# Attention's keys and values stored first and its queries made during the first gathers; GATv2's loop features added batch by batch

## The chip, the cores and the metric

One core of one Trainium2 chip. The metric is the device time of one launch in microseconds (us). PE is the matrix engine (TensorE), DVE VectorE, ACT ScalarE, POOL GpSimd, SP the queue that issues most transfers. Every view counts time from the first instruction of the profiled execution.

## The reference

A graph of 3125 nodes and 53125 edges (sorted by destination, loops among them) goes through four pre-norm residual layers. Cut to what matters here:

```python
h = jnp.maximum(_layernorm(x, axis=-1), 0.0)
x = x + gat_gat(h)          # two GATConv layers, 4 heads
h = jnp.maximum(_layernorm(x, axis=-1), 0.0)
x = x + gcn(h)
h = jnp.maximum(_layernorm(x, axis=-1), 0.0)
# GATv2: loop_attr = mean of a node's edge_attr; score = att . leaky(xl[src] + xr[dst] + eattr @ We)
x = x + gatv2_graphnorm(h)
h = jnp.maximum(_layernorm(x, axis=-1), 0.0)
# attention over edges, 8 heads of 16:
q = (h @ Wq.T + bq).reshape(n, D_HEAD, NUM_HEADS) * scaling
k = (h @ Wk.T + bk).reshape(n, D_HEAD, NUM_HEADS)
v = (h @ Wv.T + bv).reshape(n, D_HEAD, NUM_HEADS)
scores = jnp.einsum('edh,edh->eh', q[rows], k[cols])
# softmax over each destination's edges, then sum of attn * v[cols], then @ Wo.T + bo
```

## The kernel before

The kernel runs five passes over the edges: GAT1, GAT2, GCN, GATV2 and ATTN (the attention). A pass walks 416 tiles of 128 edges in 26 groups of 16 tiles; a group is worked off in four quarters of four tiles. Between two passes stands a node stage: 25 rows of nodes per partition in seven batches (`NB` = 7: six of four rows, the last of one).

**A node stage** (`to_next`, once on each engine) adds the residual, takes the layer norm (DVE, ACT), transposes the normalized rows (PE, `turn_hidden`), copies them out (ACT, `hidden`), multiplies them by the weights of the next layer (PE, `table`) and adds the bias while it copies them out of PSUM (DVE, `table`). `TF` is the number of columns of such a product and `TPART` how many node rows share one PSUM bank; two banks alternate. For the attention one product of 384 columns gives key, value and query at once. SP stores each batch into `gather_table` (in HBM), from which edges gather their source's row, and into a window table, from which a quarter loads the 42 destination rows that it touches.

**The gathers** are 416 indirect transfers per pass, issued by POOL one after the other (`gathers`, L660) into `gathered_rows`, a ring for 32 tiles. They start when all of the pass's table is stored. From the 33rd on, the gather of quarter u of group g waits until DVE has read the same quarter of group g-2 (`messages`, L1552).

**The windows** of the pass (`load_windows` on SP, L575 and L592 for the attention) start when the window table is stored in full.

**A group of a pass**: PE makes the destination's rows of each edge by a one-hot product (`edge_features`, L843 in GATV2, L848 in ATTN); DVE makes the scores (L1590 to L1609; L1600 and L1609 in ATTN); PE turns them (L884); DVE, PE and ACT take the running maximum and the exponentials; DVE multiplies weights and gathered rows (`messages`); PE sums them by destination (L868, L872).

**The queries** of the attention are kept in HBM as three bf16 parts that sum to the f32 value (`query_parts_table`). Of each batch ACT makes the first part (`first_part`, L1282), POOL the rest (`less_first`, L733), ACT the second part (`second_part`, L1288), POOL the third (`third_part`, L740), and SP stores them (`store_query`, L495). The parts lie in `q_parts`, two buffers in `edge_attr_ring`; the first part of batch b waits until the store of batch b-2 has landed. POOL also adds the output bias to x (`add_bias`, L694) in the same loop, and starts the attention's gathers only behind it.

**GATv2's loop features** (what a node's own loop edge adds to the score) begin with `xl + xr` of each node: one POOL instruction over all 25 rows (L720), behind the last table row. PE multiplies the mean edge attributes by `We` (L1048); DVE adds the two (L1484) and makes the loop scores (L1492 to L1495). PE starts the pass's edge features when DVE has added the last batch; the gathers of GATV2 stand behind L720 on POOL.

## Time and profile before

| what | value |
|---|---|
| median of 3 runs | 3053.13 us (3049.49 to 3055.58) |
| profiled execution, own time | 3051.41 us |
| its span, first to last instruction | 3049.5 us |
| PE / DVE / ACT / POOL busy | 71% / 52% / 16% / 68% |
| mean granted TensorE clock | 0.548 of full speed |

The span is 1.9 us shorter than the execution's own time. In a timeline a row is: start in us, duration in us, engine, line, operation, what is written <- what is read, shape, number of instructions merged; in brackets the idle time of the engine before it and what ended that.

### The profile page before, as it was taken

The numbers are of one execution on the slowest core, as the hardware profiler recorded it, in microseconds if no ns is written. First come the engines' busy times: TensorE is split into PE (matmuls) and PEld (weight loads), VectorE is DVE, ScalarE is ACT, GpSimd is POOL, SyncE is SP. The second block draws the span as 40 slices with busy tenths as digits, with TensorE's granted clock in tenths as the row PEclk, the third lists the DMA queues.
The fourth block names the chain that finished last, engine by engine and source line by source line (L and its number), as shares of the span: only waits on it lengthen the run. The fifth ranks groups of instructions, "written<-read, shape, count | busy, mean of one in ns | idle before, by whom it ended". The sixth has DMA issues, their size and how long they took to land. (4 is left out here: it accounts for less than half of the span.)

```text
span 3049.5 us, 56482 instructions
## 1 busy us (share of the span) xinstructions
PE 2159.7 (71%) x15263; PEld 1856.1 (61%) x15263; DVE 1589.2 (52%) x5021; ACT 483.9 (16%) x1269; POOL 2081.1 (68%) x2150
## 2 busy tenths in 40 slices
PE   2777778748777785777777756767777546677767
PEld 2666666637666674566666655766667425556656
DVE  5444444434444445121222168888888546777775
ACT  3221222112221222122222120000000320000000
POOL 3777777467777774777777637777777167777772
PEclk7555555555555555555555566666666565555555
DMA  3222222122222221444444323334343045555552
GB/s 118 55 54 54 54 54 54 31 55 54 55 54 54 54 54 32 126 123 118 119 123 125 103 84 110 114 109 120 107 116 106 0 158 151 154 157 154 153 152 73
DMA packets 189879, 285.32 MB, mean 94 GB/s; under 512 B 78814, under 2 KB 117341, under 8 KB 189548
## 3 DMA queue, kind: packets, MB, share of 16 engines
q0 software_dynamic: 73216, 165.41, 21.2%
q1 hardware_dynamic: 101196, 96.69, 10.6%
q10 hardware_dynamic: 15392, 22.38, 2.3%
q8 instruction: 27, 0.44, 0.1%
q14 instruction: 48, 0.39, 0.0%
HBM read 245.88 MB, written 38.38 MB: 93 GB/s over the span
## 5 line engine op out<-in xcount | busy, mean ns | idle before, releaser
L660 POOL DMA_INDIRECT gathered_rows<-gather_table,src_index x2080 | 1990.6, 957 | 716.6 <-issue 615.4
L868 PE MATMUL bank<-one_hot,messages 128*128 128x42 f32 x3328 | 756.7, 404 | 29.2 <-DVE acc L1572 14.0
L868 PEld LDWEIGHTS bank<-one_hot,messages 128*128 128x128 f32 x3328 | 704.5, 313 | 75.0 <-DVE acc L1572 50.4
L872 PE MATMUL bank<-one_hot,weights_and_max 128*9 128x42 f32 x3328 | 291.4, 262 | 0.0
L1552 DVE TENSOR_TENSOR messages<-gathered_rows,bank 128x512 f32<-128x512 f32 x416 | 270.8, 671 | 26.0 <-ACT weights_and_max L1199 24.8
L884 PE MATMUL bank<-constants,scores 128*64 128x128 f32 (+1 forms) x104 | 42.2, 406 | 335.8 <-DVE scores L1609 222.2
L1195 ACT ACTIVATE chunk_weights<-diff 64x129 f32<-64x129 f32 (+1 forms) x104 | 32.5, 312 | 1430.0 <-DVE diff L1698 1430.0
L1621 DVE TENSOR_TENSOR scores_sum<-bank,gathered_rows 128x64 f32<-128x64 f32 x52 | 13.3, 256 | 468.1 <-DMA gathered_rows<-gather_table,src_index 463.3
L973 PEld LDWEIGHTS bank<-one_hot,gathered_rows 128*128 128x128 f32 x832 | 186.1, 329 | 112.7 <-issue 83.2
L973 PE MATMUL bank<-one_hot,gathered_rows 128*128 128x42 f32 x832 | 197.8, 418 | 72.3 <-DMA gathered_rows<-gather_table,src_index 67.3
L872 PEld LDWEIGHTS bank<-one_hot,weights_and_max 128*9 128x9 f32 x3328 | 210.0, 123 | 32.7
L884 PEld LDWEIGHTS bank<-constants,scores 128*64 128x64 f32 (+1 forms) x104 | 14.7, 142 | 352.3 <-issue 352.3
L1773 DVE TENSOR_TENSOR acc<-acc,bank 128x42 f32 x104 | 20.7, 199 | 390.8 <-PE bank L979 390.8
L1609 DVE TENSOR_REDUCE scores<-edge_features 128x16 f32<-128x512 f32 (+1 forms) x208 | 178.6, 869 | 0.9
L1572 DVE TENSOR_TENSOR acc<-acc,bank 128x42 f32 x416 | 80.8, 194 | 172.5 <-PE bank L872 168.7
L958 PE MATMUL bank<-constants,one_hot 128*42 128x128 f32 x416 | 107.9, 415 | 72.8 <-DVE one_hot L1523 49.6
L808 PE MATMUL bank<-identity,one_hot 128*42 128x128 bf16 x832 | 116.8, 307 | 57.6 <-DVE one_hot L1523 57.6
L1181 ACT ACTIVATE one_hot_t<-bank 42x512 bf16<-42x512 bf16 x208 | 121.8, 587 | 117.2 <-PE bank L808 115.6
L1224 ACT ACTIVATE edge_features<-bank 42x512 f32<-42x512 f32 x104 | 61.4, 590 | 414.2 <-PE bank L958 414.2
L839 PEld LDWEIGHTS bank<-window_rows,one_hot_t 42*128 42x128 bf16 x2496 | 81.9, 102 | 73.4 <-issue 56.3
L839 PE MATMUL bank<-window_rows,one_hot_t 42*128 42x4 bf16 x2496 | 99.0, 164 | 34.0 <-ACT one_hot_t L1181 27.0
L890 PE MATMUL bank<-constants,running_max 64*1 64x64 f32 (+1 forms) x104 | 30.1, 289 | 129.5 <-DVE tile_max L1639 129.5
(205 smaller groups left out, 3047.5 us busy)
## 6 DMA issues: line engine op xcount, KB each, us to landing
gathered_rows<-gather_table,src_index POOLq DMA_INDIRECT x2080
one_hot<-one_hots_kept SPq DMA_DIRECT2D x52, 336.0 KB, 3.1
edge_attr_ring<-in_edge_attr_dram SPq DMA_DIRECT2D x26, 512.0 KB
one_hot_t<-one_hots_t_kept_bf SPq DMA_DIRECT2D x312, 42.0 KB
one_hots_t_kept<-edge_features ACTq DMA_DIRECT2D x104, 84.0 KB
one_hots_kept<-one_hot ACTq DMA_DIRECT2D x26, 336.0 KB, 2.5
one_hot_t<-in_edge_attr_t_dram SPq DMA_DIRECT2D x52, 128.0 KB
edge_attr_ring<-in_edge_attr_t_dram SPq DMA_DIRECT2D x52, 128.0 KB, 2.6
```

Source lines behind the costliest of these rows:

```text
L660: g.indirect_dma_start(vring[:, par * GT + k, 0:ROWF[q]], None, gtab[q][:, :], bass.IndirectOffsetOnAxis(ap=idx_all[:, gr * GT + k:gr * GT ...
L808: last = tr(p_oht[q][t % 2][0:W, j * P:(j + 1) * P], oh[:, gr.par * GT + 4 * t + j, 0:W], ident_b[:, :])
L839: last = mm(p_score[:, 4 * k:4 * k + 4], ohT_b[:W, t % 2, e], win_b[:W, gr.par * GT + n, 4 * part:4 * part + 4], start=part == 0, stop=par ...
L868: mm(sums_of(path, u, j, ZR)[0], msg[:, u % 2, j, :], ones[j], start=j == 0 or path is WIDE, stop=j == QT - 1 or path is WIDE)
L872: last = mm(sums_of(path, u, j, ZR)[1], wm[:, gr.par, k, :], ones[j], start=j == 0 or path is WIDE, stop=j == QT - 1 or path is WIDE)
L958: last = tr((b_oht, b_feat)[u % 2][0:W, j * P:(j + 1) * P], oh_sums[:, gr.par * GT + QT * u + j, :], ident)
L973: mm(sums_of(path, u, j, ED)[0], vring[:, gr.par * GT + QT * u + j, 0:D], oh_gcn[:, u % 2, j * P:j * P + W], start=j == 0 or path is WIDE, ...
L1181: func(ohT_b[:W, t % 2, :] if q in (GAT1, GAT2) else turned(path, q, t)[:W, :], p_oht[q][t % 2][:W, :], ACT.Copy).then_inc(oh_copied.sem, 1)
L1224: func(tq_sb[:W, u % 2, :], (b_oht, b_feat)[u % 2][:W, :], ACT.Copy).then_inc(bare_copied.sem, 1)
L1552: v.tensor_tensor(o, rows, w, ALU.mult).then_inc(msg_made.sem, 1)
L1572: v.tensor_tensor(aw, aw, sa, ALU.add).then_inc(added.sem, 1)
L1609: last = v.tensor_reduce(s_sb[:, 0:TH].rearrange("p (h k) -> p k h", k=GT)[:, QT * t:QT * (t + 1), :], parts, AX_X, ALU.add)
```

## The change

The attention's table holds keys and values only (256 columns, two node rows to a bank). SP stores all seven batches of it first. Behind the tables PE multiplies the same transposed rows by the query weights (25 products of 128 columns), DVE adds the bias and makes the two differences of the three-part split that POOL made before, ACT makes the first two parts behind its node stage, and four buffers hold the parts (two in `edge_attr_ring`, one in `messages`, one in `one_hot`), each with its own signal of its store. POOL keeps `add_bias` and then goes to the gathers, which wait for the stored keys and values only; the windows wait for the stored queries. In GATV2 the sum `xl + xr` is made in seven instructions, each as soon as its batch of the table is there, and DVE waits for it batch by batch.

```diff
-TF = {GAT1: 136, GAT2: 136, GCN: 128, GATV2: 256, ATTN: 384}
+TF = {GAT1: 136, GAT2: 136, GCN: 128, GATV2: 256, ATTN: 256}
...
-TPART = {GAT1: 3, GAT2: 3, GCN: 4, GATV2: 2, ATTN: 1}
+TPART = {GAT1: 3, GAT2: 3, GCN: 4, GATV2: 2, ATTN: 2}
...
-        q_parts = [ering[:, n, 0:6 * D].bitcast(BF16).rearrange("p (i s f) -> p i s f", i=TB, s=3) for n in range(2)]
+        q_parts = [mem.bitcast(BF16).rearrange("p (i s f) -> p i s f", i=TB, s=3) for mem in (
+            ering[:, 0, 0:6 * D], ering[:, 1, 0:6 * D], msg[:, :, :, :].rearrange("p a b c -> p (a b c)")[:, 0:6 * D],
+            oh_mem[:, 0:6 * D])]
...
-                            elif b > 0:
-                                store_query(b - 1)
...
-                    if q == ATTN and path is NARROW:
-                        store_query(NB - 1)
+                    for b in range(NB if q == ATTN else 0):
+                        if path is NARROW:
+                            store_query(b)
...
-                    sp.wait_ge(win_stored.sem, win_stored.at(q + 1, 0))
+                    if q == ATTN and path is NARROW:
+                        for n in range(4):
+                            sp.wait_ge(q_out[n].sem, q_out[n].at(q + 1, 0))
...
-            pool.wait_ge(tab_made.sem, tab_made.at(GATV2, PARTS[GATV2]))
-            g.tensor_tensor(loop_feat, hrow[:, :, 0:D], xr_rows, ALU.add).then_inc(loop_sum.sem, 1)
-            pool.wait_ge(loop_sum.sem, loop_sum.at(GATV2, 1))
+            for b in range(NB):
+                pool.wait_ge(tab_made.sem, tab_made.at(GATV2, parts_of(GATV2, b)[-1] + 1))
+                g.tensor_tensor(loop_feat[:, rows_of(b), :], hrow[:, rows_of(b), 0:D], xr_rows[:, rows_of(b), :],
+                                ALU.add).then_inc(loop_sum.sem, 1)
+            pool.wait_ge(loop_sum.sem, loop_sum.at(GATV2, NB))
...
-            for b in range(NB + 1):
-                if b < NB:
-                    pool.wait_ge(hn_made.sem, hn_made.at(ATTN, b + 1))
-                    add_bias(ATTN, b, R_O)
-                    less_first(b)
-                if b >= 1:
-                    third_part(b - 1)
+            for b in range(NB):
+                pool.wait_ge(hn_made.sem, hn_made.at(ATTN, b + 1))
+                add_bias(ATTN, b, R_O)
             gathers(ATTN)
...
+                def queries():
+
+                    for b in range(NB):
+                        if some(b - 3):
+                            pe.wait_ge(q_made.sem, q_made.at(ATTN, b - 3))
+                        for j, i in enumerate(batch(b)):
+                            last = mm(b_acc[b % 4][:, j * P:(j + 1) * P], hT_of[ATTN][:, i, :], wt(W_Q), start=True, stop=True)
+                        last.then_inc(q_mm.sem, 1)
+                    pe.wait_ge(q_made.sem, q_made.at(ATTN, NB))
...
-                    if some(b - 1):
-                        if path is NARROW:
-                            act.wait_ge(win_stored.sem, win_stored.at(ATTN, 16 * (b - 1)))
...
+                    act.wait_ge(q_made.sem, q_made.at(ATTN, b + 1))
+                    if b >= 4:
+                        act.wait_ge(q_out[b % 4].sem, q_out[b % 4].at(ATTN, 16 * (b // 4)))
...
+                    for b in range(NB + 2):
+                        if b < NB:
+                            query_rows(b)
+                        if path is NARROW and 1 <= b < NB + 1:
+                            less_first(b - 1)
+                        if path is NARROW and b >= 2:
+                            third_part(b - 2)
...
-                    dve.wait_ge(loop_sum.sem, loop_sum.at(q, 1))
                     for b in range(NB + 1):
                         if b < NB:
+                            dve.wait_ge(loop_sum.sem, loop_sum.at(q, b + 1))
                             dve.wait_ge(loop_mm.sem, loop_mm.at(q, b + 1))
...
                 to_next(GATV2, ATTN)
+                queries()
                 clear(ATTN)
```

On POOL, from the end of the GCN pass to the attention's first gathers (L660 before and L670 after are the gathers, L720 and L731 the sum of the loop features, L694 and L704 `add_bias`, L733 `less_first`). Before:

```order
L716 MEMSET one_hot_t 32x1024
L717 MEMSET edge_attr_ring 32x2x512
L720 TENSOR_TENSOR acc<-node_rows,gathered_rows 128x3200
L660 DMA gathered_rows<-gather_table,src_index 128x128 x416
L674 TENSOR_TENSOR node_rows<-node_rows,node_coefficients 128x4x128 x6
L674 TENSOR_TENSOR node_rows<-node_rows,node_coefficients 128x128
L726 MEMSET acc 128x3328
L727 MEMSET zacc 9x3328
L694 TENSOR_TENSOR x<-x,bias_rows 128x512
L733 TENSOR_TENSOR edge_features<-eacc,edge_attr_ring 128x512
L694 TENSOR_TENSOR x<-x,bias_rows 128x512
```

After:

```order
L726 MEMSET one_hot_t 32x1024
L727 MEMSET edge_attr_ring 32x2x512
L731 TENSOR_TENSOR acc<-node_rows,gathered_rows 128x512 x6
L731 TENSOR_TENSOR acc<-node_rows,gathered_rows 128x128
L670 DMA gathered_rows<-gather_table,src_index 128x128 x416
L684 TENSOR_TENSOR node_rows<-node_rows,node_coefficients 128x4x128 x6
L684 TENSOR_TENSOR node_rows<-node_rows,node_coefficients 128x128
L738 MEMSET acc 128x3328
L739 MEMSET zacc 9x3328
L704 TENSOR_TENSOR x<-x,bias_rows 128x512 x6
L704 TENSOR_TENSOR x<-x,bias_rows 128x128
L670 DMA gathered_rows<-gather_table,src_index 128x256 x416
```

The one sum of 3200 elements per partition became six of 512 and one of 128, and nothing of the query split is left between `add_bias` and the attention's gathers.

On SP, the attention's stores and the first loads of its pass. Before (L492 the gather table, L495 the query parts, L575 the first one-hots of the pass):

```order
L492 DMA gather_table<-gathered_rows 128x1024 x2
L495 DMA query_parts_table<-edge_attr_ring 128x1536
L492 DMA gather_table<-gathered_rows 128x1024
L495 DMA query_parts_table<-edge_attr_ring 128x1536
L492 DMA gather_table<-gathered_rows 128x256
L495 DMA query_parts_table<-edge_attr_ring 128x1536
L495 DMA query_parts_table<-edge_attr_ring 128x384
L536 TENSOR_LOAD quarter_edges
L537 ISA
L575 DMA one_hot_t<-one_hots_t_kept_bf 42x512 x3
```

(the pair of L492 and L495 stands four times in a row there, of which one is shown). After (L497 the gather table, L504 the query parts):

```order
L497 DMA gather_table<-gathered_rows 128x1024 x6
L497 DMA gather_table<-gathered_rows 128x256
L504 DMA query_parts_table<-edge_attr_ring 128x1536 x2
L504 DMA query_parts_table<-messages 128x1536
L504 DMA query_parts_table<-one_hot 128x1536
L504 DMA query_parts_table<-edge_attr_ring 128x1536 x2
L504 DMA query_parts_table<-messages 128x384
L542 TENSOR_LOAD quarter_edges
```

The stores of keys and values stand together and ahead of every store of a query batch.

On DVE, from the last table rows to the first instructions of the attention's pass. Before (L1455 keys and values, L1457 queries, of one node row each):

```order
L1455 TENSOR_TENSOR gathered_rows<-bank,bias_rows 128x256
L1457 TENSOR_TENSOR eacc<-bank,bias_rows 128x128
L1505 MEMSET carry_in 1x136
L1645 CAST row_pen_by_head<-row_pen 1x136
L1648 CAST back_pen_by_head<-back_pen_reversed 1x128
```

After (L1459 keys and values of two node rows, L1473 `query_rows`, L1482 `less_first`, L1488 `third_part`):

```order
L1459 TENSOR_TENSOR gathered_rows<-bank,bias_rows 128x512 x6
L1459 TENSOR_TENSOR gathered_rows<-bank,bias_rows 128x256
L1473 TENSOR_TENSOR eacc<-bank,bias_rows 128x512 x2
L1482 TENSOR_TENSOR edge_features<-eacc,edge_attr_ring 128x512
L1473 TENSOR_TENSOR eacc<-bank,bias_rows 128x512
L1482 TENSOR_TENSOR edge_features<-eacc,edge_attr_ring 128x512
L1488 TENSOR_TENSOR edge_attr_ring<-edge_features,edge_attr_ring 128x4x128
```

The three steps of a query batch now stand on DVE behind all table rows, staggered by one batch each.

## Rows read from the trace of the kernel before

**Rows 1.** The first line of the page.
```profile
span 3049.5 us, 56482 instructions
```

**Rows 2.** Waits of all engines in the attention's pass, 2484 to 3030 us.
```profile
DVE edge_features L1600 <- DMA gathered_rows<-gather_table,src_index: 65.3, 32, 4.2
...
POOL gathered_rows L660 <- DVE messages L1552: 4.9, 16, 0.3
```

**Rows 3.** Waits of POOL in GATV2's pass, 1808 to 2390 us.
```profile
POOL gathered_rows L660 <- DVE messages L1552: 31.9, 25, 4.0
```

**Rows 4.** Timeline where GATV2's node stage ends and its pass begins.
```profile
1799.67 8.00 PE L1048 MATMUL bank<-w_edge,eacc 64*128 64x128 f32 x32 [0.58 <-DVE gathered_rows L1457]
1799.76 6.99 POOL L720 TENSOR_TENSOR acc<-node_rows,gathered_rows 128x3200 f32<-128x3200 f32 x1 [17.68 <-DVE gathered_rows L1457]
...
1806.79 2.16 DVE L1484 SCALAR_TENSOR_TENSOR acc<-bank,norm,acc 128x128 f32<-128x128 f32 x8 [7.17 <-POOL acc L720]
1807.03 0.96 POOL L660 DMA_INDIRECT gathered_rows<-gather_table,src_index  x1 [0.27 <-POOL acc L720]
```

**Rows 5.** Timeline of GATV2's tables: products of 256 columns, and the last copies of ACT.
```profile
1772.18 3.78 PE L791 MATMUL bank<-weights,gathered_rows 128*128 128x256 f32 x8 [5.30 <-ACT gathered_rows L1139]
...
1792.15 0.60 ACT L1139 ACTIVATE gathered_rows<-bank 128x512 f32<-128x512 f32 x1 [2.01 <-PE bank L772]
...
1795.27 0.60 ACT L1139 ACTIVATE gathered_rows<-bank 128x512 f32<-128x512 f32 x1 [2.52 <-PE bank L772]
```

**Rows 6.** Timeline of the attention's tables: first product of 384 columns, second copy.
```profile
2435.44 5.36 PE L791 MATMUL bank<-weights,node_rows 128*128 128x384 f32 x8 [2.35 <-ACT node_rows L1139]
...
2441.27 0.60 ACT L1139 ACTIVATE node_rows<-bank 128x512 f32<-128x512 f32 x1 [4.16 <-PE bank L772]
```

**Rows 7.** Busy PE, PEld, DVE, ACT, POOL by stretch; then granted clock, DMA share, GB/s.
```profile
2435.00:2440.00 5.00, 4.56 (x7) 2.42 (x8) 1.70 (x6) 2.11 (x6) 0.00 (x0) 0.50 0.00 2
2440.00:2453.00 13.00, 10.84 (x38) 5.41 (x37) 8.61 (x37) 7.72 (x18) 6.11 (x6) 0.98 0.38 151
```

**Rows 8.** The chain that ended last, 2330 to 2480 us: a batch of queries.
```profile
2452.07 0.64 ACT edge_attr_ring L1282
...
2455.08 2.33 DMA query_parts_table<-edge_attr_ring
2457.49 0.64 ACT edge_attr_ring L1282
```

**Rows 9.** Timeline from the attention's first gather to its first messages, and the last gather.
```profile
2474.64 1.53 POOL L740 TENSOR_TENSOR edge_attr_ring<-edge_features,edge_attr_ring 128x512 bf16<-128x512 f32 x2
2476.32 0.99 POOL L660 DMA_INDIRECT gathered_rows<-gather_table,src_index  x1
...
2479.12 1.21 SPq L575 DMA_DIRECT2D one_hot_t<-one_hots_t_kept_bf  x3
...
2492.19 0.58 PE L848 MATMUL bank<-window_rows,one_hot_t 126*128 126x128 bf16 x4 [2.19 <-DMA window_rows<-query_parts_table]
...
2498.21 0.69 DVE L1600 SCALAR_TENSOR_TENSOR edge_features<-bank,gathered_rows 128x512 f32<-128x512 f32 x1 [2.41 <-DMA gathered_rows<-gather_table,src_index]
...
2508.36 1.28 DVE L1552 TENSOR_TENSOR messages<-gathered_rows,bank 128x512 f32<-128x512 f32 x2 [1.28 <-ACT weights_and_max L1199]
...
2996.14 0.95 POOL L660 DMA_INDIRECT gathered_rows<-gather_table,src_index  x1 [0.30 <-issue]
```

**Rows 10.** Issues of transfers, 2435 to 2480 us: count, size, us to landing.
```profile
gather_table<-gathered_rows SPq DMA_DIRECT2D x6, 512.0 KB, 3.3
...
gather_table<-gathered_rows SPq DMA_DIRECT2D x1, 128.0 KB, 2.3
```

**Rows 11.** Group of the gathers, 1800 to 2400 us: count, busy, mean ns, idle.
```profile
L660 POOL DMA_INDIRECT gathered_rows<-gather_table,src_index x416 | 402.2, 967 | 151.1 <-issue 119.0 <-DVE messages L1552 31.9 <-POOL acc L720 0.3
```

**Rows 12.** The same group of POOL in 2470 to 3000 us.
```profile
L660 POOL DMA_INDIRECT gathered_rows<-gather_table,src_index x416 | 394.3, 948 | 126.6 <-issue 121.6 <-DVE messages L1552 4.9
```

**Rows 13.** Timeline of PE in the last node stage: products of 128 columns.
```profile
3034.87 1.06 PE L1038 MATMUL bank<-weights,gathered_rows 128*128 128x128 f32 x8
```

84 lines of the change are left out of this document (50 added, 34 removed).

## The prediction

> **What bounds the kernel now.** I read the waits of POOL in the two passes that the change touches, then the chain that ended last and the timeline over the two node stages ahead of them. The span is 3049.5 us [rows 1]; the profiled execution took 3051.4, the median of the runs is 3053.1. The two passes have different limits. In the attention POOL runs unhindered: first gather at 2476.32, last at 2996.14, 415 steps in 519.8 us, so 1.25 us a gather and 20.0 a group [rows 9]. Messages end its waits 16 times, for 4.9 us in all, which is no more than the 0.3 us that lies between any two gathers, while DVE waits 65.3 us for gathered rows [rows 2]. Whatever moves the first gather there moves the end, as long as nobody else falls behind. In GATV2 it is the other way round: POOL waits 31.9 us for DVE's messages [rows 3], and the pass begins when the loop features are done. Of both passes, then, the start is what can be won: in the attention the start of the gathers, in GATV2 the start of DVE's chain.
>
> **GATV2, what is removed.** The tables are finished at 1799.67, when PE goes on to the loop products. DVE could add the first of them soon, but waits 7.17 us for POOL's sum of 6.99 us, which ends at 1806.75; only then do DVE (1806.79) and the gathers (1807.03) go on [rows 4]. After the change six of the seven adds lie under the 12 and more us of the later batches; an add of four rows costs 6.99 x 4/25 = 1.1 us against 3.12 us per batch (1792.15 to 1795.27 [rows 5]), so POOL keeps up. The last, of one row, ends near 1800.1. What is late next on DVE is PE: 32 instructions of L1048 in 8.00 us, 0.25 each; a batch has eight, so batches 0 and 1 are there at 1801.7 and 1803.7 [rows 4]. Before, DVE took both in one piece of 2.16 us, ending at 1808.95. After, the second ends at 1803.7 + 1.1 = 1804.8. Each later batch costs DVE more than PE's 2.0 us (four instructions like these, 1.1 us, and three more of 128x512), so DVE runs through from there: **4.1 us earlier**. Both ends for it: 2.0 (if POOL's small adds carry extra cost and each delays the layer norm beside it) and 5.1 (as if batch 0 alone counted). The gathers start at about 1802.4, once the last table store has landed, 4.6 us earlier; POOL has slack in this pass, so the 4.1 of DVE is what reaches the end of GATV2.
>
> **Attention, the tables.** The node stage is unchanged up to PE's first table product at 2435.44. Eight instructions of 384 columns took 5.36 us there [rows 6], at a granted clock of 0.50 [rows 7]; GATV2's eight of 256 columns took 3.78 at the same level [rows 5]. Then 1.1 us of transposes, and ACT's second copy begins at about 2440.3 instead of 2441.27 [rows 6]. From there the clock was 0.98 [rows 7] and I take GATV2's cycle of 3.12 us per batch, which has the same 256 columns and the same steps on PE and ACT; four cycles lead to 2452.8, and from such a copy to the end of the last table row it took 1799.67 - 1795.27 = 4.4 us [rows 4, 5]. The last keys and values are made at 2457.2. SP's store of one row landed 2.3 us after issue, one of four rows 3.3 [rows 10]; with the large one just ahead I take 2.8: stored at 2460.0, first gather at **2460.3 instead of 2476.32, 16.0 us earlier**. POOL itself is free by then (`add_bias` has only the normalized rows to wait for). If the clock rises one batch later, the stage loses about 1.6 us; if the last store lands at once behind its 2.3, it wins 0.5.
>
> **Attention, the queries.** This was the stage's chain: a batch took 2457.49 - 2452.07 = 5.4 us, because the next first part waited for a store (2.33 us in the chain) to free one of two buffers [rows 8]. After the change the queries begin behind the tables, and the gathers cover them; what they can still delay are the windows, and through them the first messages. PE: 1.06 us for eight instructions of 128 columns [rows 13], so the first batch is there at 2458.3. DVE then has seven batches of three steps. Two DVE instructions of 128x512 take 1.28 us, so one costs 0.61 in a row [rows 9]: 18 x 0.61 + 3 x 0.25 = 11.7 us. I add 0.8 for the ends and 0.5 for ACT's waits for the stores of batches 0 to 2 (2.5 us each, with a lap of four batches of 1.85 us: hardly a wait). The last part is made at 2471.3. Before, it was made at 2476.2 and SP's first window load was issued at 2479.12, 2.9 later [rows 9]; now at 2474.2. Before, the first message was made at 2508.36 + 0.67 = 2509.0, 29.9 us behind that load. Of these, DVE stood waiting for a gather until 2498.21, though PE's last product was ready at 2492.8 [rows 9]: 5.4 us that the earlier gathers take away. So 24.5 us: first message at 2498.7. POOL needs it for its 33rd gather at 2460.3 + 32 x 1.25 = 2500.3. **The cover holds by 1.6 us**: the full 16.0 reaches the end. It is gone if the last part comes later than 2472.9; each us beyond costs one. The second group catches up, since DVE waits for gathers in nearly every group (65.3 us in 32 waits [rows 2]).
>
> **A rule against the change.** In GATV2's pass, where DVE runs many large instructions with both inputs in SBUF, a gather takes 967 ns on average [rows 11]; in the attention's 948 [rows 12]. So the two subtractions per batch that now run on DVE while POOL gathers should cost it next to nothing: 14 of them at the whole difference of a group, (967 - 948) x 16 = 0.3 us, are under 5 us even if each costs as much as a whole group's. The Trainium skill (SBUF — State Buffer, "Who interferes with whom") says: "A DVE instruction with two SBUF inputs contends with a GpSimd instruction that reads SBUF". If a gather counts as such a reader (it reads its indices there), each subtraction would hold POOL for its whole length. The same section infers that making descriptors needs the write side only; the rows above agree with that milder reading, as far as a mean can.
>
> **The sum.** 4.1 + 16.0 = 20.1 us off the profiled execution's 3051.4 makes 3031.3; the median of the runs lies 1.7 us higher, so 3033.0.
>
> **Rivals.**
> 1. The queries come late. If ACT's waits for stores, or PE at the low clock (twice the 1.06 us, so 2.1 a batch, just above DVE's 1.85), stretch the query chain by 3 to 9 us, POOL stands at its 33rd gather for 1.4 to 7.4: 3034 to 3040. For it speaks that only 1.6 us of cover is left; against it, four buffers instead of two.
> 2. The subtractions hold the gathers: 12 of 0.68 us and two of 0.3 are 8.7 us on POOL, which nothing gives back: 3041.7. Against it stands the small difference of means above. This is the strict reading of the page named there.
> 3. GATV2's gain is lost: the pass swallows it, because something else ends its start (the clearing of the accumulators, the windows). Only 16.0 is left: 3037. Against it: nothing but the loop features is waited for there [rows 4].
> 4. Slower. The split stays as serial as it was. Starting at 2458.3, behind the tables instead of beside them, seven batches at the old 5.4 us end at 2496.1: 23.2 us beyond the cover, 3.1 us more than the whole gain (3056). The point from which it decides is 5.0 us a batch; from 5.8 upward the kernel is slower by over 0.2%, at 6.5 it is 3064. That would need the third and fourth buffer to be useless, for instance stores that take over 7 us because the gathers run beside them. In the trace such a store landed in 2.3 us, though none ran beside gathers [rows 8].
> 5. It does nothing: the attention's pass turns out to be bound by DVE's chain just behind the gathers, and an earlier first gather is waited away. Then only GATV2's 4 us show: 3049. Against it stand the 65.3 us that DVE waits for gathers.
>
> **How the numbers follow.** Forecast (both terms within 3 us) 0.60; rival 1, 0.16; rival 2, 0.07; rival 3, 0.07; rival 4, 0.04; rival 5, 0.06. The time is the forecast's, 3033. Its own range is 3029 to 3037; the case of rival 3 and nearly all of rival 1 lie below 3041, and three runs of before differ by 6 us among themselves, so 3026 to 3043. A difference under 0.2% (6.1 us) can't be told from none. Faster: the forecast, rivals 1 to 3: 0.90. Same: rival 5 and half of rival 4, 0.07. Slower: 0.03.
>
> **What would show it.** In the changed profile: POOL's seven adds under the tables, and its first GATV2 gather some 2.8 us behind the last table row; DVE's first loop instruction some 2 us behind PE's first loop product. In the attention's node stage ACT's copies 3.1 us apart; the first gather 16 us earlier relative to the first table product (24.9 us behind it instead of 40.9); the last query part about 36 us behind that product; POOL waiting for messages at its 33rd gather by less than 1 us; 1.25 us per gather throughout. I am wrong if gathers beside the query steps take clearly more than 0.95 us, if the first messages come later than 40 us behind the first gather, or if DVE's waits for gathers vanish over the whole pass.

## The result, and the profile after

On one chip the changed kernel took 3034.4 us (median of 4 runs, 3031.4 to 3037.5) against 3052.3 for the kernel before (4 runs, 3049.5 to 3055.6): ratio 0.994, 95% interval 0.9928 to 0.9953. That is 17.9 us, and the 3033 of the prediction lies 1.4 us beside it. On a second chip, with five runs of the changed kernel (median 3037.9 us) against fifteen of the one before, it was 16.7 us (0.9944, 0.9931 to 0.9958). The profiled execution of the changed kernel is the slowest of its four (3037.5 us), and GATv2's first table product, up to which nothing was changed, is 2.7 us later in it than in the profile before (1774.86 against 1772.18 in [rows 5]). So I compare distances inside a stage, not times of day.

**The start of GATv2's pass.** The rows that answer to [rows 4, 5]: first PE's first two table products of the stage with the transposes between (one view of PE), then all engines where the tables end. Columns are start, duration, engine, line, operation, and in brackets the idle time before with what ended it.

```profile
1784.37 3.78 PE L785 MATMUL bank<-weights,gathered_rows 128*128 128x256 f32 x8 [4.53 <-ACT gathered_rows L1144]
1787.95 1.06 PE L766 MATMUL bank<-constants,one_hot 128*128 128x128 f32 x4
1789.69 1.99 PE L785 MATMUL bank<-weights,gathered_rows 128*128 128x256 f32 x8 [0.69 <-ACT gathered_rows L1144]
```

```profile
1801.91 1.68 POOL L731 TENSOR_TENSOR acc<-node_rows,gathered_rows 128x512 f32<-128x512 f32 x2 [1.84 <-DVE gathered_rows L1462]
...
1802.80 5.61 PE L1042 MATMUL bank<-w_edge,eacc 64*128 64x128 f32 x22 [0.58 <-DVE gathered_rows L1462]
...
1805.09 1.12 DVE L1522 SCALAR_TENSOR_TENSOR acc<-bank,norm,acc 128x128 f32<-128x128 f32 x4 [2.34 <-PE bank L1042]
1805.77 0.97 POOL L670 DMA_INDIRECT gathered_rows<-gather_table,src_index  x1 [2.17 <-DMA gather_table<-node_rows]
...
1807.09 1.13 DVE L1522 SCALAR_TENSOR_TENSOR acc<-bank,norm,acc 128x128 f32<-128x128 f32 x4 [0.88 <-PE bank L1042]
```

POOL's adds are out of the way; DVE follows PE by 2.29 us, and the gathers start 3.0 us behind the last table row (1802.74). Measured from the first table product to DVE's first large instruction of the pass, which runs through from here, the stage took 54.92 us (1774.86 to 1829.78) instead of 58.34 (1772.18 to 1830.52).

**The start of the attention's pass.** The rows that answer to [rows 6, 7]: PE's first tables, then ACT's copies.

```profile
2434.56 3.71 PE L785 MATMUL bank<-weights,node_rows 128*128 128x256 f32 x8 [2.35 <-ACT node_rows L1144]
2438.10 0.60 PE L766 MATMUL bank<-constants,one_hot 128*128 128x128 f32 x4
...
2442.51 1.99 PE L785 MATMUL bank<-weights,node_rows 128*128 128x256 f32 x8 [0.69 <-ACT node_rows L1144]
```

```profile
2438.74 0.60 ACT L1144 ACTIVATE node_rows<-bank 128x512 f32<-128x512 f32 x1 [2.50 <-PE bank L766]
2441.86 0.60 ACT L1144 ACTIVATE node_rows<-bank 128x512 f32<-128x512 f32 x1 [0.24 <-PE bank L766]
...
2451.21 0.60 ACT L1144 ACTIVATE node_rows<-bank 128x512 f32<-128x512 f32 x1 [2.52 <-PE bank L766]
```

The copies are 3.12 us apart, as in GATv2. Next, what answers to [rows 9]: the timeline of the changed kernel from the first gather to the first messages, with DVE's last query step between.

```profile
2457.85 0.99 POOL L670 DMA_INDIRECT gathered_rows<-gather_table,src_index  x1 [10.77 <-DMA gather_table<-gathered_rows]
...
2469.52 0.28 DVE L1488 TENSOR_TENSOR messages<-edge_features,messages 128x128 bf16<-128x128 f32 x1
...
2474.55 1.22 SPq L585 DMA_DIRECT2D one_hot_t<-one_hots_t_kept_bf  x3
...
2498.27 1.28 DVE L1588 TENSOR_TENSOR messages<-gathered_rows,bank 128x512 f32<-128x512 f32 x2 [1.28 <-ACT weights_and_max L1204]
2499.23 0.95 POOL L670 DMA_INDIRECT gathered_rows<-gather_table,src_index  x1 [0.86 <-DVE messages L1588]
...
2981.05 0.95 POOL L670 DMA_INDIRECT gathered_rows<-gather_table,src_index  x1 [0.30 <-issue]
```

The first gather is 23.29 us behind the first table product instead of 40.88: 17.6 us earlier. POOL waits at its 33rd gather for the first messages, 0.86 us with the usual 0.30 in it. But from the first gather to the last it now takes 523.2 us, not 519.8, and 54.65 us lie behind the last one, not 53.4. So of 17.6 us at the start 12.9 are left at the end of this execution (first table product to the end of the span: 614.06 before, 601.14 after). Most of the experiments ask where those 4.7 us went. The group of gathers over the pass, which answers to [rows 12] (count | busy, mean ns | idle before, by what ended it):

```profile
L670 POOL DMA_INDIRECT gathered_rows<-gather_table,src_index x416 | 397.0, 954 | 137.9 <-issue 119.9 <-DMA gather_table<-gathered_rows 10.8 <-DVE messages L1588 7.3
```

A gather is 6 ns longer on average, 2.7 us over the pass; which gathers these are stands behind run 8. The waits that answer to [rows 2], in 2457 to 2985 us (total, times, longest):

```profile
DVE edge_features L1636 <- DMA gathered_rows<-gather_table,src_index: 49.2, 26, 2.7
...
POOL gathered_rows L670 <- DVE messages L1588: 7.3, 22, 0.9
```

DVE still waits for gathers in nearly every group, so the pass is still POOL's. In GATv2 the wait of [rows 3] is unchanged: 31.7 us in 25 times.

### The profile page after: what moved, and what is told of

It is laid out like the page before. It is cut to its first block and busy times, and to the rows that moved or that the text cites. A ratio compares the mean times of both kernels' runs of the same rounds, so it can differ in the third digit from the quotient of the medians.

```text
span 3035.7 us, 56567 instructions
## 1 busy us (share of the span) xinstructions
PE 2155.7 (71%) x15313; PEld 1859.8 (61%) x15313; DVE 1597.5 (53%) x5005; ACT 485.6 (16%) x1269; POOL 2074.4 (68%) x2142
## 5 line engine op out<-in xcount | busy, mean ns | idle before, releaser
L670 POOL DMA_INDIRECT gathered_rows<-gather_table,src_index x2080 | 1997.5, 960 | 730.0 <-issue 615.8
```

What stands on the lines that cost most here:

```text
L670: g.indirect_dma_start(vring[:, par * GT + k, 0:ROWF[q]], None, gtab[q][:, :], bass.IndirectOffsetOnAxis(ap=idx_all[:, gr * GT + k:gr * GT ...
```

## The experiments

Runs 1 to 4 shared one chip and runs 5, 6, 9 and 10 another, each with 15 runs of the kernel before. Runs 7 and 8 are single executions on a third chip. The distances that I read from every profile stand in one table further down.

**1. The changed kernel again.**

> The changed kernel once more, so that the others of this group have it beside them on one chip. Of the 17.6 us by which the first gather of attention's pass came earlier behind the stage's first table product, 12.9 were left at the end of the span: the pass's gathers took 523.2 us from the first to the last instead of 519.8, and 54.65 us lay behind the last one instead of 53.4. Theory: 1.3 us of that belong to the start (0.6 us of waiting for the first messages, 0.7 us on two gathers beside the query steps), and the rest is how one execution differs from another; then this profile shows a pass anywhere between 520.5 and 523.5 us, and the ratio to the kernel before is 0.9940 within 0.0010. Rival: the queries behind the keys leave the pass in another phase of DVE's and POOL's work, which costs about 3 us every time; then the pass takes 523 us again.

Measured: 0.9944 (0.9931 to 0.9958). The first gather came 24.14 us behind the first table product, the pass took 522.9 us, and 52.4 us lay behind it. So the longer pass came back and the longer end did not: that one was chance.

**2. GATv2's part alone.**

```
-            pool.wait_ge(tab_made.sem, tab_made.at(GATV2, PARTS[GATV2]))
-            g.tensor_tensor(loop_feat, hrow[:, :, 0:D], xr_rows, ALU.add).then_inc(loop_sum.sem, 1)
+            for b in range(NB):
+                pool.wait_ge(tab_made.sem, tab_made.at(GATV2, parts_of(GATV2, b)[-1] + 1))
+                g.tensor_tensor(loop_feat[:, rows_of(b), :], ...).then_inc(loop_sum.sem, 1)
```

> The kernel before with only GATv2's loop features added batch by batch; attention's tables are as before. Theory (prediction less the cost of the held row shifts): DVE's first instruction of GATv2's pass comes 54.9 us behind the stage's first table product instead of 58.3, all of it is kept to the end, and the time is 3.4 us shorter, ratio 0.9989. Rival A: the 4.1 us of the prediction are there and the missing 0.6 us are chance: ratio 0.9987, which a distance of 54.2 us inside the stage would show. Rival B: GATv2's pass is bound by its messages and gives the gain back: ratio 1.000.

(Of the edit POOL's part is shown; DVE's wait, batch by batch, changes with it as in the whole change.)

Measured: 0.9990 (0.9981 to 0.9999), 3.1 us. The distance to the pass is 54.33 us, 4.0 less than before. That is the sign of rival A (54.2 us), not of the theory (54.9): most of what is missing to the 4.1 was chance, and run 4 shows of what kind. The gain is kept: from GATv2's first table product to the attention's it is 659.38 us instead of 663.26, 3.9 less. Rival B falls.

**3. The attention's part alone.** GATv2's edit, on POOL and DVE, reversed in the changed kernel.

> The changed kernel with GATv2's loop features added in one instruction again; attention as changed. Theory: the first gather of attention's pass comes 23.3 us behind the first table product, and 13 to 16 us of the 17.6 are left at the end; the time is 13.5 to 16 us shorter than before, ratio 0.9947 to 0.9956, and with GATv2's 3.4 us the two parts add up to the whole change. Rival: the parts don't add up (the sum of the two differences is over 2 us away from that of the whole change), since GATv2's shift moves attention's stage into another phase.

Measured: 0.9950 (0.9936 to 0.9963), 15.3 us. With GATv2's 3.1 that makes 18.3; the whole change gave 16.7 on this chip. The parts add up within what these intervals (2.7 to 4.1 us either way) can say.

**4. POOL's small adds behind the layer norms.** In the profile after, DVE's small row shift takes 1.18 and 1.27 us beside POOL's new adds:

```profile
1789.03 1.27 POOL L731 TENSOR_TENSOR acc<-node_rows,gathered_rows 128x512 f32<-128x512 f32 x1 [3.02 <-DVE gathered_rows L1462]
...
1789.13 1.18 DVE L1384 SCALAR_TENSOR_TENSOR ln_vectors<-ln_mean_var,ln_vectors 128x4 f32<-128x4 f32 x1
```

I held that for the reason why GATv2 gave 3.4 us and not the predicted 4.1.

```
+            pool.wait_ge(hn_made.sem, hn_made.at(GATV2, NB))
             for b in range(NB):
                 pool.wait_ge(tab_made.sem, tab_made.at(GATV2, parts_of(GATV2, b)[-1] + 1))
...
+            pool.wait_ge(hn_made.sem, hn_made.at(ATTN, NB))
             for b in range(NB):
-                pool.wait_ge(hn_made.sem, hn_made.at(ATTN, b + 1))
                 add_bias(ATTN, b, R_O)
```

> The changed kernel, and POOL waits for the last layer norm of the stage before its first loop add in GATv2 and before its first bias add in attention; all adds are still made, later. Theory: POOL's 128x512 add of two SBUF operands holds DVE's small row shift (0.17 us alone, 1.18 and 1.27 us beside it). Without it both are back at 0.17 us, ACT's third copy of GATv2 comes 4.7 us behind the second instead of 5.31, and the kernel is 0.6 us faster than the changed one (ratio to before 0.9938 if that is 0.9940); in attention, where the copies stay 3.12 us apart, nothing is won. Rival A: the row shifts wait for something else (ACT's square root), and stay at 1.2 us. Rival B: POOL's adds, now back to back, end later than the last table row and delay the gathers: the first GATv2 gather is more than 3.0 us behind the last table row and the kernel is slower than the changed one.

Measured: 0.9939 (0.9925 to 0.9952), nothing that can be told from run 1. Inside the stage there is nothing either: all row shifts are back under 0.3 us, so they were indeed held by the adds, and yet the pass starts 56.98 us behind the first table product, against 56.97 in run 1. My theory of this loss falls. What differs between executions is where PE's high clock sets in. PE in run 1, the same three rows as above:

```profile
1784.73 3.78 PE L785 MATMUL bank<-weights,gathered_rows 128*128 128x256 f32 x8 [4.53 <-ACT gathered_rows L1144]
1788.31 1.06 PE L766 MATMUL bank<-constants,one_hot 128*128 128x128 f32 x4
1790.06 3.78 PE L785 MATMUL bank<-weights,gathered_rows 128*128 128x256 f32 x8 [0.69 <-ACT gathered_rows L1144]
```

Here the third product still runs at the low clock, 3.78 us for what takes 1.99 at the high one, and the stage is 2.05 us longer than in the first profile after (56.97 against 54.92). The granted clock of PE was 0.50 over this third product (1790.1 to 1793.6 us) and 1.00 over the third product of the first profile after (1789.7 to 1791.5). In the profile before, the second product took 3.64 and the transposes behind it 0.60; in the profile after 3.78 and 1.06, so the third product begins 0.44 us later behind the first one (14.83 against 14.39). The loop products, which follow the last table row, still begin 0.45 us later (27.94 against 27.49). Counted from them, where neither profile has the low clock any more, DVE's first large instruction comes 26.98 us behind instead of 30.85. So 3.9 us were won there. Of the 0.7 us between the 4.1 predicted and the 3.4 read, 0.45 are the clock and 0.2 the change itself.

**5. The gathers behind the queries.**

```
             for b in range(NB):
                 pool.wait_ge(hn_made.sem, hn_made.at(ATTN, b + 1))
                 add_bias(ATTN, b, R_O)
+            pool.wait_ge(q_split.sem, q_split.at(ATTN, NB))
             gathers(ATTN)
```

> The changed kernel, and POOL waits for the last part of the queries before attention's first gather: keys first and tables of 256 columns stay, the cover of the query chain by the first gathers is gone. Theory: the gathers start behind the queries, 36.5 us behind the first table product instead of 23.3 to 24.2; against that the two slow gathers and the wait for the first messages at the start (about 1.9 us in the first three groups of gathers) go, so the kernel is 10 to 11 us slower than the changed one: ratio to before about 0.9975. The pass then takes 520.5 to 521.5 us if the gathers that are held later in the pass stay as in the changed kernel. Rival: all that the pass of the changed kernel is longer (3.3 us) comes from its start, and the pass is back at 519.8 us. Rival for the cover: if the queries were not hidden at all in the changed kernel, this one would be no slower (ratio 0.994).

Measured: 0.9962 (0.9948 to 0.9975). POOL in its timeline:

```profile
2468.39 0.99 POOL L670 DMA_INDIRECT gathered_rows<-gather_table,src_index  x1 [22.23 <-DVE messages L1489]
```

That is 35.29 us behind the first table product. Against run 1 the first gather is 11.15 us later, and the stretch from that product to the end 9.3 us longer (608.7 against 599.4); by the ratios, on different chips, it is about 5.5 us. I had expected 10 to 11 us and 0.9975, which is at the very edge of the measured interval; and that interval overlaps the changed kernel's (0.9931 to 0.9958), so the times alone place the cost of the lost cover badly. So of the 17 us or so by which the gathers start earlier, some 11 come from the cover by the gathers, and the rest from the shorter chain of tables and queries itself; how much of the 11 reaches the end, 5 or 9 us, these runs leave open. The first three groups take 60.10 us again, and the pass 520.2: the cost of the start goes away together with the query steps beside it.

**6. Two buffers instead of four.** The wait on ACT is shown; the lists of buffers and signals shrink with it.

```
-                    if b >= 4:
-                        act.wait_ge(q_out[b % 4].sem, q_out[b % 4].at(ATTN, 16 * (b // 4)))
+                    if b >= 2:
+                        act.wait_ge(q_out[b % 2].sem, q_out[b % 2].at(ATTN, 16 * (b // 2)))
```

> The changed kernel with two buffers for the query parts instead of four: from the third batch on ScalarE's first copy waits for the store of the batch two before. It prices the cover. Stores issued in the changed kernel land 2.3 to 4.6 us later, so a batch takes about 2.7 us instead of 2.1 and the last part is made about 4 us later (39 us behind the first table product instead of 35.2), the window loads and with them the first messages too. Theory: the cover of the changed kernel is used up (POOL waits 0.5 us for the first messages), so each us goes to the end: POOL's wait before its 33rd gather grows from 0.5 to 4 or 5 us and the kernel is 3.5 to 5 us slower than the changed one, ratio about 0.9955. Rival A: a serial split, 5.4 us for each batch: the last part 20 us later, the kernel no faster than before. Rival B: the gathers have slack elsewhere, and the wait is made good in the pass: ratio 0.994 as the changed kernel.

Measured: 0.9983 (0.9974 to 0.9992), about 12 us slower than the changed kernel (the profiled execution, the slowest of eleven, 16.5); both my 4 us and the 20 of rival A missed. ACT in its timeline, three batches in a row:

```profile
2470.65 0.63 ACT L1284 ACTIVATE edge_attr_ring<-eacc 128x512 bf16<-128x512 f32 x1 [4.12 <-DMA query_parts_table<-edge_attr_ring]
...
2475.87 0.63 ACT L1284 ACTIVATE edge_attr_ring<-eacc 128x512 bf16<-128x512 f32 x1 [4.07 <-DMA query_parts_table<-edge_attr_ring]
...
2481.17 0.63 ACT L1284 ACTIVATE edge_attr_ring<-eacc 128x512 bf16<-128x512 f32 x1 [4.15 <-DMA query_parts_table<-edge_attr_ring]
```

A batch takes 5.3 us: as slow as before the change [rows 8], which is the mechanism of rival A, 16 us late instead of 20. My expectation had let two batches share that lap. But on ACT the second part of a batch is queued behind the first part of the next one, which waits for the landed store of the batch before; so no store is issued until the one ahead of it has landed. SP's first window load is at 2493.17, 57.27 us behind the first table product; in run 1 it was 41.03. The 33rd gather:

```profile
2517.48 0.94 POOL L670 DMA_INDIRECT gathered_rows<-gather_table,src_index  x1 [16.58 <-DVE messages L1588]
```

The loads come 16.2 us later and POOL waits 15.6 us longer there (16.58 against 0.95). That is the rule of the prediction, each us beyond the cover costs one, as far as the gathers' wait goes. It also shows how near rival 4 was: what kept it away is the third and fourth buffer.

**7. The subtractions replaced by copies with one operand** (the second and third query parts then hold other numbers; a single execution). One of the two is shown.

```
-                        v.tensor_tensor(q_rest[b % 2][:, 0:n, :], q_rows[:, rows_of(b), :], q_parts[b % 4][:, 0:n, 0, :],
-                                        ALU.subtract).then_inc(q_less_first.sem, 1)
+                        v.tensor_copy(q_rest[b % 2][:, 0:n, :], q_rows[:, rows_of(b), :]).then_inc(q_less_first.sem, 1)
```

> The changed kernel with each of VectorE's two subtractions of a query batch (two operands in SBUF) replaced by a copy of its first operand (one operand), so the second and third parts of the queries hold other numbers; stores, loads, waits and everything behind them stay. Theory: the slow gathers at the start of attention's pass (two of 1.15 and 1.44 us in the changed kernel, three of 1.44 us in two of its variants, 0.95 us otherwise) are held by those subtractions, and the first 13 gathers are all under 1.05 us here; the first three groups of 16 gathers take 60.1 to 60.8 us instead of 61.6 to 62.1, the rest being the wait for the first messages. Rival: the slow gathers come from the query stores' packets or from ScalarE's copies beside them, and two or three of them stay at 1.15 to 1.45 us.

Measured: 3036.7 us, each of the first 30 gathers takes under 1.0 us, and the first three groups 60.70 us. The query stores and ACT's copies were still there, so the rival falls. That the number of operands decides is not shown by this run, since none of its gathers happened to be issued clearly inside a copy. The profile after shows it: in the attention's pass 82 gathers were issued inside DVE's score reductions (one operand) and 54 inside its message products (`gathered_rows` and a PSUM bank), and none of these took over 1.0 us. How the hold looks in the changed kernel, DVE and POOL of its timeline:

```profile
2460.04 0.68 DVE L1488 TENSOR_TENSOR edge_attr_ring<-edge_features,edge_attr_ring 128x512 bf16<-128x512 f32 x1
2460.40 1.15 POOL L670 DMA_INDIRECT gathered_rows<-gather_table,src_index  x1 [0.30 <-issue]
...
2461.84 0.73 DVE L1488 TENSOR_TENSOR edge_attr_ring<-edge_features,edge_attr_ring 128x512 bf16<-128x512 f32 x1
2461.85 0.95 POOL L670 DMA_INDIRECT gathered_rows<-gather_table,src_index  x1 [0.30 <-issue]
...
2465.55 0.68 DVE L1488 TENSOR_TENSOR one_hot<-edge_features,one_hot 128x512 bf16<-128x512 f32 x1
2465.61 1.44 POOL L670 DMA_INDIRECT gathered_rows<-gather_table,src_index  x1 [0.30 <-issue]
```

A gather that is issued while a subtraction of two SBUF operands is under way loses about what is left of it, 0.20 us at 2460.40 and 0.49 at 2465.61, since the next instruction stands 0.60 us behind the subtraction's start. At 2461.85, issued 0.01 us behind the subtraction, the gather is not held and DVE is, by 0.05 us. A subtraction that begins well inside a gather (at 2459.44, the gather at 2459.15) took its usual 0.68 us and the gather its 0.95. The Trainium skill (SBUF — State Buffer, "Who interferes with whom") says that a DVE instruction with two SBUF inputs contends with a GpSimd instruction that reads SBUF: this trace agrees that a gather counts as one, but only two of the 14 subtractions held one, for 0.7 us together. The pass as a whole still took 523.0 us in run 7, though its start was cheap. So the rest of its length is something else.

**8. The kernel before again** (a single execution).

> The kernel before once more, for the distances that differ between executions. Theory: the pass of attention takes 519.8 us again and its first three groups 60.1 to 60.3 us (the changed order costs 1.5 to 1.9 us there each time); the distance from GATv2's first table product to DVE's first instruction of the pass is 58.1 us if the high clock sets in during the second table product and about 60.2 us if it does so during the third. Rival: the pass of the kernel before also comes out at 522 to 523 us in some executions, and then the longer pass is no cost of the change.

Measured: 3058.4 us (another execution on that chip took 3055.5); the pass of the kernel before took 522.5 us in this execution, with its first three groups at 60.35. The rival holds, outside the start. Its group of gathers, beside [rows 12]:

```profile
L660 POOL DMA_INDIRECT gathered_rows<-gather_table,src_index x416 | 396.9, 954 | 126.8 <-issue 119.0 <-DVE messages L1552 7.6
```

954 ns, the same as in the changed kernel, where the first profile had 948. Two things lengthen it. From the 49th gather on, those under 1.0 us take 0.948 us on average instead of 0.9455, which makes 0.9 us; the profile after and run 7 have 0.948 too, the other nine 0.945 to 0.946, and what sets it stays open. And 14 gathers take over 1.0 us instead of 6, for 2.3 us in all instead of 0.8. Nearly all of the long ones are the 7th of a group. DVE and POOL in run 1's timeline:

```profile
2590.31 0.43 DVE L1699 TENSOR_TENSOR_SCAN carry_row<-row_pen_by_head,carry_in 1x136 f32<-1x136 f32 x1
2590.42 1.07 POOL L670 DMA_INDIRECT gathered_rows<-gather_table,src_index  x1 [0.30 <-issue]
```

The gather is issued 0.11 us behind the start of a scan of two SBUF operands. In some groups the gather comes out long (issued 0.04 to 0.14 us behind the scan's start), in others the scan does (0.45 to 0.50 us instead of 0.43, the gather up to 0.04 us behind or just ahead); which of them it was differed from execution to execution of one kernel.

**All distances.** Worked out from the timelines, in us. "Start" is from GATv2's first table product to DVE's first large instruction of its pass, "keys" from the attention's first table product to its first gather, "3 groups" from there to the 49th gather, "others" from the 49th to the last.

```
                         start   keys   3 groups   others
before                   58.34   40.88    60.19    459.6
before again             58.56   39.51    60.35    462.2
GATv2 part alone         54.33   40.89    60.11    459.7
attention part alone     58.12   23.78    62.05    461.3
changed                  54.92   23.29    61.72    461.5
changed again            56.97   24.14    62.06    460.8
adds behind norms        56.98   24.15    61.74    461.0
gathers behind queries   56.86   35.29    60.10    460.1
two buffers              56.92   24.15    77.77    459.9
one-operand copies       54.10   23.03    60.70    462.3
transposes ahead         52.80   20.53    61.80    460.0
the same, one-hots first 52.86   20.52    61.62    460.1
```

The "3 groups" sort by what is done: 60.1 to 60.4 where the queries don't lie beside the gathers, 61.6 to 62.1 where they do, 60.7 where they do with one-operand copies (two buffers apart, whose wait lies in them). The "others" sort by nothing: 459.6 to 462.2 where the gathers come behind the queries, 459.9 to 462.3 where they lie beside them.

**9 and 10. A faster order.** In the traces of the changed kernel PE waits 0.69 us in each 3.12 us cycle for the copy of the transposes that it has just made (see PE's rows above). I let the transposes of the next batch go ahead of the table product, and in a second kernel also moved SP's wait for the stored queries behind its first one-hot loads (the edit shown is the order on PE, which both have).

```
+                        ahead = b >= {GATV2: NB, ATTN: NB - 1}[nxt]
+                        if ahead and b < NB + 4:
+                            turn_hidden(nxt, b - 4)
                         if b >= 5:
                             table(nxt, b - 5)
-                        if 4 <= b < NB + 4:
+                        if 4 <= b < NB + 4 and not ahead:
                             turn_hidden(nxt, b - 4)
```

> The changed kernel with another order on PE in the last iterations of the two stages that lead into GATv2 and attention: the transposes of the next batch stand ahead of the table product of this one, from the iteration of the third table (GATv2) or the second (attention) on. In the changed kernel PE waits 0.69 us in each 3.12 us cycle for ScalarE's copy of the transposes that it has just made. Theory: that wait goes, a cycle takes 2.4 to 2.6 us (product 1.83, transposes 0.44, and what is between), over five cycles of attention 2.5 to 3.5 us and over three of GATv2 1.5 to 2 us; the first gather of attention is 20.5 us behind the first table product instead of 23.3 to 24.2, and the kernel is 4 to 5 us faster than the changed one: ratio 0.9925 to 0.993. Rival A: VectorE's two adds of a batch (0.69 us each, 0.87 apart) or the two table banks bound the cycle at 3 us, and nothing is won. Rival B: the queries, which begin behind the last table product too, come as much earlier, but not their stores' landing; the wait for the first messages grows by 1 us.

> As the kernel with the transposes ahead, and SyncE waits for the stored queries only before its first window loads, so that the first three one-hot loads (1.23 us of issue, 1.43 with the gap) stand before that wait. Theory: the first window loads are issued 1.4 us earlier against the landing of the last query store, the first message 1.4 us earlier, and POOL's wait of 0.5 us before the 33rd gather goes: 0.5 us faster than the kernel with the transposes ahead alone, too little for the times, to be read in the waits. Rival: the added waits stand in front of every window load and cost SyncE time in each group, so that the loads of the windows bound the pass; then the pass is longer than 523 us.

Measured: 0.9911 (0.9898 to 0.9925) and 0.9914 (0.9900 to 0.9927), against 0.9962 for the gathers behind the queries on the same chip. At 3028.0 and 3027.8 us the two are the fastest here, 25 us faster than the kernel before, and by the ratios some 9 to 10 us faster than the changed one (from different chips, where the changed one had 0.994). That is about twice the 4 to 5 us that I had expected. PE in the attention's node stage:

```profile
2434.93 0.60 PE L766 MATMUL bank<-constants,one_hot 128*128 128x128 f32 x4
2435.68 1.99 PE L785 MATMUL bank<-weights,node_rows 128*128 128x256 f32 x8
2437.51 0.60 PE L766 MATMUL bank<-constants,one_hot 128*128 128x128 f32 x4
2438.43 1.99 PE L785 MATMUL bank<-weights,node_rows 128*128 128x256 f32 x8 [0.33 <-ACT node_rows L1147]
...
2441.49 1.99 PE L785 MATMUL bank<-weights,node_rows 128*128 128x256 f32 x8 [0.62 <-ACT node_rows L1147]
```

The products are 2.75 and 3.06 us apart, then 2.26 (2443.75), where ACT has only copies left to make; I had expected 2.4 to 2.6 throughout. The attention's first gather comes at 20.53 us, 2.8 to 3.6 earlier than in the changed kernel, and GATv2's pass 2.1 to 4.2 us earlier, of which up to 2 us are the clock's rise. These two make 4.9 to 7.8 us; for the rest of the 9 to 10 no run has a cause. The moved wait of SP did nothing to the time: POOL's wait at the 33rd gather was gone in both kernels already, because three of the first gathers, issued inside subtractions, take 1.44 to 1.46 us each and POOL arrives later. The rival for it, a longer pass, falls too (521.7 us in both).

## Why the prediction was right, step by step

**GATv2: 4.1 predicted, 3.4 read, 3.9 at equal clock.** The path was as told: POOL's adds under the tables, PE's loop product next late, DVE 2.29 us behind it (about 2), gathers 3.0 us behind the last row (2.8). The 0.45 us between 3.4 and 3.9 are the clock in one stage of one execution (run 4). With both kernels in executions in which the second product takes 3.40 and 3.43 us, it is 58.12 - 54.33 = 3.8. I had put the lower end, 2.0, on POOL's adds delaying the layer norms. They do hold the row shifts for 1.0 to 1.1 us each, but in run 4 taking that away changed nothing. An add costs 1.27 us, not 1.1, under the same cover.

**Tables: 16.0 predicted, 17.6 read, 16.7 over all profiles.** Second copy 4.18 us behind the first product (4.86 predicted), because the high clock was there for the transposes; four cycles 12.47 (12.5); from the last such copy to the last row made 4.28 (4.4); from there to the first gather 2.36 (3.1, the landing and 0.3 of issue). Over the three rows of the table with the old order (40.43 on average) and the six with the changed one (all but the gathers behind the queries and the transposes ahead: 23.76) it is 16.7. The clock didn't rise a whole batch later in any of them, so the 1.6 us for that case stay untested; it rose within the second product instead of ahead of it in three of the six, which made 0.85 us between the two executions of the changed kernel.

**Queries: cover of 1.6 us predicted, 0.6 us too little measured.** The last part was made 35.2 us behind the first product (36 predicted), but its store took longer: window loads 4.75 us behind it instead of 2.9, so 40.0 us behind the product (38.8). The store that counts is the last one, of 96 KB: it landed in 3.8 us instead of 2.3 before the change. The issue list of the changed kernel (size, median us to landing) and, below it, that of the gathers behind the queries:

```profile
query_parts_table<-messages SPq DMA_DIRECT2D x1, 384.0 KB, 3.5
query_parts_table<-one_hot SPq DMA_DIRECT2D x1, 384.0 KB, 3.4
```

```profile
query_parts_table<-messages SPq DMA_DIRECT2D x1, 384.0 KB, 2.3
query_parts_table<-one_hot SPq DMA_DIRECT2D x1, 384.0 KB, 2.3
```

A large store landed in 3.4 or 3.5 us beside the gathers and in 2.3 without them, the 2.33 of [rows 8]; I had taken the undisturbed value. First message 64.4 us behind the product (63.3). And the gathers had started earlier than told. This is the term that I mis-sized. It is rival 1's mechanism, at 0.6 us, below the 1.4 us at which I had let it begin. Run 6 confirms the slope of one for one at the gathers' wait (16.2 us later, 15.6 waited).

**Two of my three signs of being wrong came.** The first message was ready 41.1 us behind the first gather (I had named 40), and gathers beside the query steps took up to 1.44 us. So the claims that the cover holds and that the steps cost the gathers nothing were wrong, each by a small size (0.6 and 0.7 us); the third sign, DVE's waits for gathers gone, did not come.

**The rule against the change: partly true.** I had taken the subtractions as next to nothing, and the sum has no term for them. They cost 0.7 us in the first profile after, and up to 1.5 in the kernel with the transposes ahead. That is within the bound of 14 x 0.3 us that I had worked out, but means over a pass, in which few gathers are issued inside such an instruction, could not tell it from nothing; it is far less than the 8.7 us of rival 2.

**The sum.** Predicted 4.1 + 16.0 = 20.1. By the steps as measured: 3.9 + 16.7, less 1.4 to 2.0 us for the start of the pass (60.1 to 60.4 against 61.7 to 62.1), is 19. The medians gave 17.9 and 16.7, with intervals of some 4 us either way, so the last 1 or 2 us can't be placed. That the first of them lies only 1.4 us beside the forecast is in part luck: the tables gave 0.7 us more than I said, the start of the pass took back 1.4 to 2.0 that my sum did not have, and on the second chip the distance to the 20.1 was 3.4. In the one profile, 1.5 us of the 4.7 given back were the start; 1.9 lay in the later gathers (0.8 in more of the held ones, 0.9 in 2.6 ns on each of the others) and 1.3 behind the last gather, and these come and go in executions of one and the same kernel. That 1.5 us as a whole is shown (runs 5, 7); its split between 0.7 on held gathers and 0.6 on the wait rests on single rows. One sum of chances was off by a hundredth: rival 5 and half of rival 4 make 0.08, not 0.07.

Rivals 3 and 5 fall by runs 2 and 3. Rival 4 did not happen, but run 6 shows its mechanism alive at two buffers.

## What to carry to other kernels

A pass that is bound by one queue is worth starting as soon as its own table is there; whatever it doesn't need can be made under its first steps, as long as the slack until the first consumer is added up to the end of the transfers, not of the arithmetic. How many buffers that needs follows from the landing time of a store beside the pass, so take it with a margin: two buffers gave back two thirds of this change. Before a difference of 1 or 2 us is explained, read the same distance in a second execution: here the clock's rise moved a stage by 2 us, and held and slightly longer gathers a pass by 2.7 us.

## What the runs showed of the hardware

- DVE's small instruction with two SBUF operands (128x4) took 0.17 us alone and 1.18 us beside a 1.27 us add of POOL that had begun 0.10 us earlier. It was held for nearly the whole add.
- An indirect gather's issue on POOL took 0.95 us, and up to 1.46 when it was issued 0.05 to 0.42 us behind the start of a DVE subtraction of two SBUF operands; issued inside a reduction of one operand (82 times in the profile after) or inside a product with one operand in PSUM (54 times) it stayed under 1.0.
- The granted clock of PE rose at different points of the same node stage in different executions: by the products' durations during the second one (3.40 to 3.64 us), behind it (3.78, then 1.99), or only behind the third (3.78 for all three, at a granted clock of 0.50). Each product of eight that still falls under the low clock costs 1.8 us.
- Query stores of 384 KB landed in 3.4 to 3.6 us (medians) beside running gathers in the profile after, and in 2.3 to 2.8 in run 5, where the gathers began behind them. The last one, of 96 KB, took 3.8 us in the profile after, 3.1 in run 5, where the first gather was issued beside it, and 2.3 in the kernel before.
